# Last round of a fused attention and FFN kernel: seven rotating banks for the up tiles, early products of the first down tile, accumulators four deep

## What was changed

In the last round only: the groups of the up tiles rotate over seven banks (all but `pf[:, 0]`), accumulators of either kind are four deep (slots 0 to 3 of `ffn` held the next pair's input, which the last round has not), and a product of down tile 0 into `pf[:, 0]` is issued after each odd up tile from `h` = 7, eight in all. Behind the up tiles come eight products of down tile 1, then the last three of tiles 0 and 1, then tiles 2 and 3.

```diff
+        last_banks = (pq[:, 0], pq[:, 1], pq[:, 2], po[:], pf[:, 1], pf[:, 2], pf[:, 3])
         def bank(q, h, g):
+            if q == PAIRS - 1:
+                return last_banks[(KT * h + g) % len(last_banks)]
+        def acc_buf(q, w, j):
+            if q == PAIRS - 1:
+                return ffn[:, 4 * (1 - w) + j % 4]
+            return ffn[:, 4 + 2 * w + j % 2]
...
+            def last_up(q, h):
+                if h == 0:
+                    pe.wait_ge(yh_ready, KT * q + KT)
+                    pe.wait_ge(yl_ready, KT * q + KT)
+                    pe.wait_ge(prod_done, 2 * UNITS * PAIRS)
+                    pe.wait_ge(later_ready, UNITS * PAIRS)
+                    pe.wait_ge(o_read, UNITS * PAIRS)
+                for g in range(KT):
+                    n = KT * h + g
+                    back, by = divmod(n - len(last_banks), KT)
+                    if KT <= n < len(last_banks):
+                        pe.wait_ge(y_scaled, TT * (q - 1) + n - KT + 2)
+                    elif n >= len(last_banks) and by < 2:
+                        pe.wait_ge(t_ready, 4 * FT * q + 2 * back + 1 + by)
+                    elif n >= len(last_banks):
+                        pe.wait_ge(acc_ready, 4 * FT * q + 2 * back - 1 + by)
+                    for part in range(2):
+                        last = pe.matmul(bank(q, h, g), gu_val[:, h // 2 + h % 2 * FT, g], yT[:, part, g],
+                                         start=(part == 0), stop=(part == 1))
+                    last.then_inc(pu_done, 1)
+
+            def last_down(q, tt, js):
+                if js[0] == 0:
+                    if tt == 0:
+                        pe.wait_ge(y_scaled, TT * (q - 1) + 1)
+                    elif tt == 1:
+                        pe.wait_ge(t_ready, 4 * FT * (q + 1) - 2)
+                    else:
+                        pe.wait_ge(acc_ready, 4 * FT * (q + 1) - 5 + tt)
+                for j in js:
+                    pe.wait_ge(h_ready, FT * q + j + 1)
+                    last = pe.matmul(pf[:, tt], hT[:, j, tt * P:(tt + 1) * P], w_down[:, j],
+                                     start=(j == 0), stop=(j == FT - 1))
+                if js[-1] == FT - 1:
+                    last.then_inc(dn_done, 1)
+
+            def last_round(q):
+                for h in range(GU):
+                    last_up(q, h)
+                    if h % 2 == 1 and h >= 7:
+                        last_down(q, 0, ((h - 7) // 2,))
+                last_down(q, 1, range(FT - 3))
+                last_down(q, 0, range(FT - 3, FT))
+                last_down(q, 1, range(FT - 3, FT))
+                last_down(q, 2, range(FT))
+                last_down(q, 3, range(FT))
...
-            iteration(None, PAIRS - 1, None)
+            last_round(PAIRS - 1)
...
-                acc = ffn[:, 4 + 2 * w + j % 2]
-                if w == 0 and j >= 2:
-                    dve.wait_ge(gg_ready, FT * q + j - 1)
-                if w == 1 and j >= 2:
-                    dve.wait_ge(h_ready, FT * q + j - 1)
+                acc = acc_buf(q, w, j)
+                deep = 4 if q == PAIRS - 1 else 2
+                if h == 0 and q == PAIRS - 1:
+                    dve.wait_ge(xT_done, KT * PAIRS)
+                    dve.wait_ge(h_ready, FT * q)
+                if w == 0 and j >= deep:
+                    dve.wait_ge(gg_ready, FT * q + j - deep + 1)
+                if w == 1 and j >= deep:
+                    dve.wait_ge(h_ready, FT * q + j - deep + 1)
```

More of the change, by code:

```diff
@@ L198, in xattn_ffn @@
         pm = pq[:, 2]
+        last_banks = (pq[:, 0], pq[:, 1], pq[:, 2], po[:], pf[:, 1], pf[:, 2], pf[:, 3])
         def spare(q, h):
-            if isinstance(q, int) and q == PAIRS - 1:
-                return h % 2 == 1
             return h == 0 or h % 2 == 1 and h >= SPARE + (LATE if q == 0 else 0)
@@ L533, in sum_t @@
                 pool.wait_ge(acc_ready, 4 * FT * q + 2 * h + 2)
-                acc = ffn[:, 4 + 2 * (h % 2) + h // 2 % 2]
+                acc = acc_buf(q, h % 2, h // 2)
                 pool.tensor_tensor(acc, acc, ts[:, h % TDEEP, 1], ALU.add).then_inc(tsum_ready, 1)
@@ L539, in gated @@
                 pool.wait_ge(gg_ready, FT * q + j + 1)
-                pool.tensor_tensor(hT[:, j], ffn[:, 6 + j % 2], th[:, j % 2], ALU.mult
+                pool.tensor_tensor(hT[:, j], acc_buf(q, 1, j), th[:, j % 2], ALU.mult
                                    ).then_inc(h_ready, 1)
@@ L706, in tanh @@
                     act.wait_ge(o_ready, TT * q)
-                act.activation(th[:, j % 2], ffn[:, 4 + j % 2], ACT.Tanh, scale=0.5).then_inc(th_ready, 1)
+                act.activation(th[:, j % 2], acc_buf(q, 0, j), ACT.Tanh, scale=0.5).then_inc(th_ready, 1)
             def down_squares(q, tt):
@@ L987, in ffn_up @@
                 elif spare(q, h) and (prev < 0 or not spare(q, prev)):
[L989 to L992, removed]
+                    pe.wait_ge(prod_done, 2 * UNITS * (q + 2))
+                    pe.wait_ge(later_ready, UNITS * (q + 2))
+                    pe.wait_ge(o_read, UNITS * (q + 2))
                 for g in range(KT):
@@ L1308, in gate @@
                 dve.wait_ge(th_ready, FT * q + j + 1)
-                dve.scalar_tensor_tensor(th[:, j % 2], th[:, j % 2], 1.0, ffn[:, 4 + j % 2],
+                dve.scalar_tensor_tensor(th[:, j % 2], th[:, j % 2], 1.0, acc_buf(q, 0, j),
                                          ALU.add, ALU.mult).then_inc(gg_ready, 1)
```

## What the kernel has to compute

```python
def _L0_ffn_ref(x, gate_up_packed, gate_up_scales, down_packed, down_scales):
    w_gu = _dequant_fp4(gate_up_packed, gate_up_scales, 128)     # [2816, 512]
    w_down = _dequant_fp4(down_packed, down_scales, 128)         # [512, 1408]
    gate_up = jnp.einsum('bsh,oh->bso', x, w_gu)
    gate, up = (gate_up[..., :I], gate_up[..., I:])              # I = 1408
    h = jax.nn.silu(gate) * up
    y = jnp.einsum('bsi,hi->bsh', h, w_down)
    rms = jnp.sqrt(jnp.mean(y * y, axis=-1, keepdims=True) + EPS)
    return y / rms
x = x + _L0_xattn_ref(_layernorm(x, axis=-1), ctx_2048, ctx_2048, ...)   # x: (8, 256, 512)
x = x + _L0_ffn_ref(_layernorm(x, axis=-1), ...)
```

## The kernel as it stood

| what | us |
|---|---|
| median of 3 runs (537.6 to 538.22) | 537.66 |
| the profiled execution's own time | 538.07 |
| its span | 536.4 |
| PE / DVE / POOL / ACT busy | 492.7 / 390.9 / 332.8 / 295.1 |
| PE's last-round up tiles begin | 446.39 |
| PE's last-round down products begin | 493.40 |
| from the end of the down products to the end of the span | 4.8 |

### One profiled run, no edit

One profiled execution on the slowest core, in us unless ns is written; L12 is line 12 of the kernel. 1 busy time (PEld: TensorE's weight loads), 2 busy tenths in 40 slices (PEclk: granted clock), 3 DMA queues, 4 the chain that ended last, 5 costly groups with the idle time before them and its releaser, 6 DMA issues.

```text
span 536.4 us, 8218 instructions
## 1 busy us (share of the span) xinstructions
PE 492.7 (92%) x2752; PEld 284.4 (53%) x2752; DVE 390.9 (73%) x691; ACT 295.1 (55%) x639; POOL 332.8 (62%) x371
## 2 busy tenths in 40 slices
PE   0989996899999899999999999999999989989996
PEld 0556773437777344567774445577764443323442
DVE  4976878978898988278878997478879754777301
ACT  0356854387877342688877334788863125765010
POOL 2064546188887764568887883678879644888401
PEclk9988997999999999999999999999999999999999
DMA  8964037074103200366015001671000010200001
GB/s 273 253 208 148 3 107 266 16 265 156 41 2 133 104 0 2 107 214 232 0 41 198 0 1 42 203 270 40 1 1 1 20 40 20 79 0 1 21 20 39
DMA packets 22235, 47.81 MB, mean 89 GB/s; under 512 B 1841, under 2 KB 8881, under 8 KB 21681
## 3 DMA queue, kind: packets, MB, share of 16 engines
q1 hardware_dynamic: 22192, 47.28, 25.7%
HBM read 37.31 MB, written 4.33 MB: 78 GB/s over the span
## 4 chain that ended last, share of the span: by engine, by line
PE 63%; DVE 16%; POOL 7%; issue 6%; ACT 5%; DMA 1%; DVEq 0%; POOLq 0%; ACTq 0%
PE pf L1028 26%; PE pf L1013 14%; PE pq L883 6%; PE po L943 4%; PE pq L895 3%; POOL dmat L494 3%; POOL hT L540 2%; PE pq L1013 2%; PE po L917 2%; PE pf L1047 2%; DVE ffn L1296 2%; DVE dmat L1201 2%; ACT dmat L664 2%; DVE th L1309 1%; PE pq L842 1%
## 5 line engine op out<-in xcount | busy, mean ns | idle before, releaser
L1013 PE MATMUL pf<-yT,gu_val 128*128 128x512 f16 x552 | 158.7, 381 | 5.6 <-DVE ffn L1300 2.4
L1028 PE MATMUL pf<-w_down,hT 128*128 128x512 f32 x352 | 154.0, 595 | 1.7 <-DVE w_down L1364 1.7
L535 POOL TENSOR_TENSOR ffn<-ffn,ts 128x512 f32<-128x512 f32 x88 | 118.2, 1346 | 28.0 <-DVE ffn L1300 21.1
L1028 PEld LDWEIGHTS pf<-w_down,hT 128*128 128x128 f32 x352 | 65.9, 190 | 83.7 <-issue 77.2
L698 ACT ACTIVATE ts<-pf,gu_scale 128x512 f32<-128x512 f32 x138 | 86.9, 682 | 17.1 <-PE pf L1013 15.9
L1013 PEld LDWEIGHTS pf<-yT,gu_val 128*128 128x128 f16 x552 | 62.7, 121 | 52.2 <-DVE ffn L1300 8.9
L664 ACT ACTIVATE dmat<-negm,aT 128x128 f32<-128x128 f32 x248 | 77.6, 393 | 0.5 <-DMA negm<-negm_dram 0.5
L943 PEld LDWEIGHTS po<-v_sb,dmat 128*128 128x128 f32 x384 | 66.2, 191 | 8.0
L540 POOL TENSOR_TENSOR hT<-ffn,th 128x512 f32<-128x512 f32 x44 | 57.7, 1316 | 19.9 <-DVE th L1309 19.9
L494 POOL TENSOR_SCALAR_AFFINE_SELECT dmat<-dmat 128x512 f32<-128x512 f32 x64 | 44.2, 706 | 27.1 <-ACT dmat L664 27.1
L1296 DVE SCALAR_TENSOR_TENSOR ffn<-pf,gu_scale,ts 128x512 f32<-128x512 f32 x69 | 51.4, 745 | 12.7 <-ACT ts L698 12.1
(11 more groups left out here) (128 smaller groups left out, 678.7 us busy)
## 6 DMA issues: line engine op xcount, KB each, us to landing
negm<-negm_dram SPq DMA_DIRECT2D x31, 512.0 KB, 5.6
ffn<-in_x SPq DMA_DIRECT2D x4, 1024.0 KB, 6.7
xT<-in_ctx_T SPq DMA_DIRECT2D x16, 256.0 KB, 5.8
ctx_sb<-in_ctx SPq DMA_DIRECT2D x4, 1024.0 KB, 5.4
x_sb<-in_x SPq DMA_DIRECT2D x4, 1024.0 KB, 5.3
x_res<-x_sb SPq DMA_DIRECT2D x4, 1024.0 KB, 4.7
out<-x_res SPq DMA_DIRECT2D x16, 256.0 KB, 2.1
ts<-in_gate_up_bytes SPq DMA_DIRECT2D x4, 352.0 KB, 9.3
```

The lines of the kernel that those rows point to most:

```text
L535: pool.tensor_tensor(acc, acc, ts[:, h % TDEEP, 1], ALU.add).then_inc(tsum_ready, 1)
L1013: ins = pe.matmul(bank(q, h, g), gu_val[:, h // 2 + h % 2 * FT, g], yT[:, part, g], start=(part == 0), stop=(part == 1))
L1028: last = pe.matmul(pf[:, tt], hT[:, j, tt * P:(tt + 1) * P], w_down[:, j], start=(j == 0), stop=(j == FT - 1))
```

## Measured

The edit saved 1.8% of the run time.

| | before | after |
|---|---|---|
| median, us (4 runs each) | 537.94 | 529.23 |
| ratio, 95% interval | | 0.982 (0.980 to 0.985) |
| span of the profiled execution | 536.4 | 527.2 |
| PE: first up product of the last round | 446.39 | 446.44 |
| PE: last up tile over, last run of down products begins | 493.40 | 490.53 |

The kernel is 8.7 us faster by the medians; the two profiled spans differ by 9.2 us, and all of that lies in the last round, which starts at the same time in both (446.39 and 446.44).

The account below looks back on a forecast made before the run. The prediction took TensorE to bound the last round, with 8.9 us of idle time in its up tiles. Removing that less 0.5 us for waits saves 8.4 us, giving 529.3 us, range 528.3 to 531.2.

Parts of the forecast that it names:

- TensorE's idle time in the last round: Up tiles of the last round: 47.0 us for 38.1 us of TensorE work, so 8.9 us idle on the path.
- the loop: Last round's up tiles: VectorE's accumulator reuse waits for GpSimd's gating product two blocks back, stretching a pair to 4.60 us.
- What GpSimd and VectorE need: Late up tiles: GpSimd busy 4.0 us a pair, VectorE 3.6, so TensorE's 4.33 with products would be the limit.
- The 0.5 us allowed for waits: Up tiles with early products: 0.5 us of remaining waits, as seven banks instead of eight shorten TensorE's lead.
- the 38.22 us of down products: End of the last round: 44 down products on TensorE in 38.22 us, 0.87 us each.
- The slower end: Early products, issued in order, hold TensorE; eight pairs at 5.6 us end near 539.1 us; slower by over 0.2%: 0.03.

## Looking back

### Why the prediction was right

The forecast was 529.3 us for a measured 529.23, and a saving of 8.4 for a measured 8.7. The mechanism was the forecast one, but not every step held. That the time came within 0.1 us is luck: the launches of the changed kernel lie between 528.26 and 529.83, those of the kernel before between 537.6 and 540.18, and two terms of the sum were off by about 0.8 us together.

**TensorE's idle time in the last round was the whole stake.** The prediction took 47.0 us of up tiles for 38.1 us of work, so 8.9 us idle. This held: the work measures 38.0. After the change TensorE has no wait in the up phase, and from its first up product to the end of the span the last round went from 90.0 to 80.8 us.

**The cause of the measured gain is that this idle time was taken away, by two parts of the change, each of which alone takes half of it or more.** The prediction gave a sum for both together; the runs part them, by the time from the first up product to the end, one profile each. Seven banks alone: 0.9 us (90.0 to 89.1), not visible in the medians. Early products on top of the banks, accumulators still two deep: 6.0 us more (to 83.2; the kernel took 531.5 us). Depth four on top of that: 2.4 us (to 80.8). In the other order depth brings 4.3 us (89.1 to 84.8; 532.9 us) and the products about 4. They overlap, because filling idle time and removing it compete for the same microseconds. With the depth at two, a pair of up tiles with its product needs 4.31 us of TensorE and the loop grants 4.60, so the product costs nothing.

**The loop.** The prediction said that a loop set the 4.60 us a pair of up tiles: VectorE may not reuse an up accumulator before GpSimd's gating product two blocks back is done. This held: with depth two restored in the changed kernel, VectorE's idle time and the 4.60 us came back, and without early products, only the up accumulators four deep gave the time of both kinds four deep (last round 85.0 and 84.8 us).

**What GpSimd and VectorE need was mis-sized.** The prediction read 4.0 and 3.6 us a pair from busy times of the kernel before and concluded that the pair would fall "to about 4.0 or what TensorE needs". Freed of the loop both took 4.14 and had hardly a pause. The reason is that they hold one another up; the 4.0 read before already held a part of it, since one of the two additions of a pair took 1.58 us there and the other 1.27. VectorE's gate has both tensor operands in SBUF; while it and GpSimd's addition overlap, the gate takes up to 1.20 us (mean 1.13) instead of 0.68 and two additions 2.95 instead of 2.50. With one operand of the gate taken from PSUM instead, the additions took 1.26 us, the gate 0.68, the pair 3.70, and the kernel without early products went from 532.9 to 530.3 us (0.990 and 0.983 of the kernel before on the same chip); in the same run the additions were back at 2.96 us for two where the gate read SBUF again. The Trainium skill, page "SBUF — State Buffer", section "Who interferes with whom", states that a VectorE instruction with two SBUF inputs contends with a GpSimd instruction that reads SBUF; in its section "Summary: rules for kernel authors" it adds that the second one to issue is blocked until the first finishes. The trace agrees: in the changed kernel an addition of 1.26 us started at 470.23, the gate at 470.86 lasted 1.20, about 0.5 longer than alone, and the next addition, from 471.47, took 1.72, about 0.5 longer too. It cost the change nothing only because TensorE's 4.31 us a pair is above 4.14; the prediction had no term for it, so that it did no harm is luck. Without the early products it is what limits the last round: with seven banks and depth four that took 84.8 us, and 81.6 with the gate's operand moved. What moving the operand would give with accumulators two deep, where the longer addition stands in the loop, was not run.

**The 0.5 us allowed for waits was zero**, since every early product starts 2.5 us or more after GpSimd has its block ready. And the 38.22 us of down products, which the prediction carried over as pure work (0.87 us each), hid about 0.3 us of waiting for the last gated block; a product takes 0.86, and eight products of tile 1 now cover those gates. These two, about 0.8 us, are the difference between the 8.4 forecast and the 9.2 of the spans.

**The slower end.** The prediction priced early products that hold TensorE, eight pairs at 5.6 us, at 539.1 us. Its own terms give 537.66 + 8 x (5.6 - 4.33) - 8.9 = 538.9. It did not come: TensorE's pair took 4.31 us.

### What to carry to other kernels

When an engine idles because a chain of other engines turns too slowly, independent work of its own put into the gaps can be worth as much as a faster chain: here, with seven banks in both cases, 6.0 us for reordering against 4.3 for deeper buffers. Expect both together to give less than the sum of the parts (8.4, not 10.3).

To find what sets a turn, follow one turn of the chain of waits: a buffer that is released at its end names the loop, and here only that buffer had to be deeper. Then don't take the freed pace from busy times measured inside the loop: once freed, two engines meet at other moments, and here the place of one operand decided between 4.14 and 3.70 us a pair.

### What the runs showed of the hardware

The busy time of an instruction can contain a wait for another engine. The gate of 128x512 elements showed 0.68 us where it started first, up to 1.20 when it started inside a GpSimd addition, and 0.68 again with an operand in PSUM. The groups by form list no idle time for it (0.0 and 0.1); only the mean of the form shows it. VectorE's additions of a group from PSUM, with one tensor in SBUF, kept 0.74 to 0.75 us in every run, beside the same GpSimd additions.

Two rows of VectorE's and GpSimd's timelines of the changed kernel show one such turn:

```profile
470.86 1.20 DVE L1369 SCALAR_TENSOR_TENSOR th<-th,ffn 128x512 f32<-128x512 f32 x1
```

```profile
471.47 1.72 POOL L543 TENSOR_TENSOR ffn<-ffn,ts 128x512 f32<-128x512 f32 x1
```

The GpSimd addition before ran from 470.23 to about 471.5. The gate started inside it and ended at 472.06, some 0.6 us after its end; the addition that started at 471.47 is the longer one of the two.

The later the gate starts inside the addition, the shorter it looks, and it ends at the same distance. Another gate of the changed kernel:

```profile
487.61 1.01 DVE L1369 SCALAR_TENSOR_TENSOR th<-th,ffn 128x512 f32<-128x512 f32 x1
```

The addition beside it ran from 486.80 to 488.07 and the gate ended at 488.62, again some 0.6 us later. In the kernel before, the gate came first, and the addition was the one to be held (1.58 us instead of 1.27):

```profile
469.85 0.68 DVE L1309 SCALAR_TENSOR_TENSOR th<-th,ffn 128x512 f32<-128x512 f32 x1
```

```profile
470.08 1.58 POOL L535 TENSOR_TENSOR ffn<-ffn,ts 128x512 f32<-128x512 f32 x1 [0.56 <-ACT ts L698]
```
